# Statistics of the second layer norm by ScalarE: two passes in place of bn_stats, and the squared length worked out of them

**Profiler page.** One profiled execution on the slowest core, in us unless ns is written; L12 is line 12 of the kernel. 1 busy time (PEld: TensorE's weight loads), 2 busy tenths in 40 slices (PEclk: granted clock), 3 DMA queues, 4 the chain that ended last, 5 costly groups with the idle time before them and its releaser, 6 DMA issues.

```text
span 1969.5 us, 29309 instructions
## 1 busy us (share of the span) xinstructions
PE 1907.5 (97%) x8839; PEld 1542.5 (78%) x8839; DVE 1606.4 (82%) x2129; ACT 587.6 (30%) x687; POOL 735.0 (37%) x328
## 2 busy tenths in 40 slices
PE   3999998999999999999999999999999999999998
PEld 3888886777777777777777777777777777777777
DVE  6955777998888888888888888888888888888886
ACT  3134233332232222333223223322332233322321
POOL 3024453433333333333333333333333333333330
PEclk9999998999999999999999999999999999999999
DMA  4103111122222222222222222222222222222211
GB/s 125 44 22 91 34 69 43 64 101 81 85 82 80 83 85 82 79 84 85 85 85 85 80 81 84 85 85 85 85 85 85 85 85 84 80 81 85 83 58 45
DMA packets 46819, 153.51 MB, mean 78 GB/s; under 512 B 5381, under 2 KB 5506, under 8 KB 46410
## 3 DMA queue, kind: packets, MB, share of 16 engines
q1 hardware_dynamic: 46794, 153.17, 23.6%
HBM read 151.87 MB, written 1.28 MB: 78 GB/s over the span
## 4 chain that ended last, share of the span: by engine, by line
PE 92%; DVE 5%; DMA 1%; issue 1%; ACT 1%; DVEq 0%; SPq 0%
PE psum L1363 29%; PE psum L1364 29%; PE psum L1365 29%; PE psum L1424 2%; PE psum L1569 2%; DMA h<-x 1%; DVE work L944 1%; PE psum L1385 1%; DVE h L1211 0%; DVE h L1208 0%; DVE attn L1262 0%; DVE r_lo L924 0%; DVE bn L949 0%; DVE h L1197 0%; DVE r_lo L1051 0%
## 5 line engine op out<-in xcount | busy, mean ns | idle before, releaser
L1313 DVE SCALAR_TENSOR_TENSOR h<-psum,attn,h 125x512 f32<-125x512 f32 x819 | 605.3, 746 | 231.9 <-PE psum L1365 220.5
L1363 PE MATMUL psum<-w_hi,r_hi 128*125 128x512 f32 x1626 | 646.6, 398 | 6.5 <-DVE h L1280 4.4
L1364 PE MATMUL psum<-w_hi,r_lo 128*125 128x512 f32 x1626 | 647.6, 398 | 0.0
L1365 PE MATMUL psum<-w_lo,r_hi 128*125 128x512 f32 x1626 | 644.8, 397 | 0.0
L638 POOL TENSOR_TENSOR t_all<-raw 128x1024 f32<-128x1024 f32 x126 | 305.9, 2428 | 792.3 <-DVE unit_lo L924 669.9
L1363 PEld LDWEIGHTS psum<-w_hi,r_hi 128*125 128x125 f32 x1626 | 303.9, 187 | 86.6 <-issue 4.8
L1365 PEld LDWEIGHTS psum<-w_lo,r_hi 128*125 128x125 f32 x1626 | 302.5, 186 | 78.4
L1364 PEld LDWEIGHTS psum<-w_hi,r_lo 128*125 128x125 f32 x1626 | 302.8, 186 | 76.5
L1365 PE MATMUL psum<-unit_lo,r_hi 128*125 128x512 f32 x882 | 346.4, 393 | 0.0
L1363 PE MATMUL psum<-unit_hi,r_hi 128*125 128x512 f32 x882 | 346.2, 393 | 0.0
L1364 PE MATMUL psum<-unit_hi,r_lo 128*125 128x512 f32 x882 | 344.8, 391 | 0.0
(11 more groups left out here) (193 smaller groups left out, 1295.5 us busy)
## 6 DMA issues: line engine op xcount, KB each, us to landing
raw<-L_ffn_value_weight SPq DMA_DIRECT2D x252, 512.0 KB, 3.7
raw<-L_mix_w_qkv SPq DMA_DIRECT2D x3, 1024.0 KB, 16.3
raw<-L_gnn_Wr_t SPq DMA_DIRECT2D x3, 1024.0 KB, 7.9
raw<-L_gnn_Wl_t SPq DMA_DIRECT2D x3, 1024.0 KB, 5.7
raw<-L_ffn_value_weight SPq DMA_DIRECT2D x2, 1024.0 KB, 4.8
h<-x SPq DMA_DIRECT2D x5, 250.0 KB
xm<-x SPq DMA_DIRECT2D x1, 1250.0 KB
out<-xm SPq DMA_DIRECT2D x5, 250.0 KB
```

Source lines behind the costliest of these rows:

```text
L1313: dve.scalar_tensor_tensor(out=h[:, t, :], in0=bank_at(PAIR_BANK[name])[0:TP, :], scalar=weight(p, kind, t), in1=h[:, t, :], op0=ALU.mult, ...
L1363: pe.matmul(dest, lhs[0], rhs[0], start=start, stop=False, **more)
L1364: pe.matmul(dest, lhs[1], rhs[0], start=False, stop=False, **more)
L1365: return pe.matmul(dest, lhs[0], rhs[1], start=False, stop=stop, **more)
```

**Old kernel.**

| what | value |
|---|---|
| time, median of 3 runs (lowest to highest) | 1971.2 us (1970.58 to 1972.44) |
| the profiled execution: its time, its span | 1971.28 us, 1969.5 us |
| busy over the whole span: TensorE, VectorE, ScalarE, GpSimd | 97%, 82%, 30%, 37% |
| chain that ended last, shares: TensorE, VectorE, ScalarE | 92%, 5%, 1% |
| last graph layer's first `add` by VectorE | starts at 293.53 us |
| TensorE's transposes of the normalised tiles 3 and 4, in the chain | from 328.48 us (1.11 us) and from 335.63 us (0.55 us) |
| the five Relu of the distances by ScalarE, in the chain | from 339.52 us (1.57 us) |
| first pair's products | from 365.70 us |

**Reference program.**

```python
def _layernorm(x, axis=-1, eps=1e-05):
    m = jnp.mean(x, axis=axis, keepdims=True)
    v = jnp.var(x, axis=axis, keepdims=True)
    return (x - m) / jnp.sqrt(v + eps)

def _L0_ffn_ref(x, positions, scales, value_weight, out_W, out_b):      # 625 rows of 512, 128 experts
    diff = x[:, :, None, :] - positions[None, None, :, :]
    distances = jnp.linalg.norm(diff, axis=-1)
    interactions = scales / (distances + 0.1)
    attn = jax.nn.softmax(interactions, axis=-1)
    out = jnp.einsum('btn,btd,nde->bte', attn, x, value_weight)
    return out @ out_W.T + out_b

xn = _layernorm(x, axis=-1)
x = x + gnn(xn, edge_index, ...) + mix(xn[None], ...)[0]     # three graph layers; linear attention
x = x + _L0_ffn_ref(_layernorm(x, axis=-1)[None], ...)[0]
```

**Change tried.** ScalarE takes the statistics of the second norm: one pass over the tile with Copy sums -x/512 (the negated mean), a second with Square and that sum as bias sums the squared deviations, and a square root follows. VectorE's bn_stats and bn_aggr of `stats2` go, and it applies the norm with add and multiply. ScalarE's pass over the normalised tile for `x2_sq` goes; VectorE multiplies the sum of squared deviations twice by the reciprocal of the deviation, for all five tiles at once, behind the norm of the fifth.

```diff
+            def x2_stats_of(i):
+
+                act.wait_ge(x2_ready, i + 1)
+                link(act.activation(act_dump[0:TP, :], xm[:, i, :], ACT.Copy, scale=-1.0 / D,
+                                    accum_out=x2_stats[:, 0, i:i + 1]))
+                link(act.activation(act_dump[0:TP, :], xm[:, i, :], ACT.Square, bias=x2_stats[:, 0, i:i + 1],
+                                    accum_out=x2_stats[:, 1, i:i + 1]))
+                act.activation(x2_stats[:, 2, i:i + 1], x2_stats[:, 1, i:i + 1], ACT.Sqrt, scale=1.0 / D,
+                               bias=ln_eps[:, :]).then_inc(x2_std_ready, 1)
...
                     elif step == "stats2":
-                        ln_std_of(ln_index(1 + LAYERS, i))
+                        x2_stats_of(i)
                     elif step == "norm" and not last:
                         h_hi(l + 1, i)
-                    elif step == "norm2":
-                        act.wait_ge(x2n_ready, i + 1)
-                        act.activation(act_dump[0:TP, :], h[:, i, :], ACT.Square,
-                                       accum_out=x2_sq[:, i:i + 1]).then_inc(x2_sq_ready, 1)
...
-            act.wait_ge(x2_sq_ready, T)
+            act.wait_ge(x2_sq_ready, 1)
...
-                    elif step == "stats2":
-                        dve.wait_ge(x2_ready, i + 1)
-                        ln_stats(ln_index(1 + LAYERS, i), xm[:, i, :])
                     elif step == "norm2":
-                        n = ln_index(1 + LAYERS, i)
-                        dve.wait_ge(var_ready, n + 1)
-                        ln_rstd_of(n)
-                        ln_apply(n, h[:, i, :], xm[:, i, :]).then_inc(x2n_ready, 1)
+                        dve.wait_ge(x2_std_ready, i + 1)
+                        link(dve.reciprocal(x2_stats[:, 3, i:i + 1], x2_stats[:, 2, i:i + 1]))
+                        dve.tensor_scalar(h[:, i, :], xm[:, i, :], x2_stats[:, 0, i:i + 1], x2_stats[:, 3, i:i + 1],
+                                          ALU.add, ALU.mult).then_inc(x2n_ready, 1)
+                        if i == T - 1:
+                            link(dve.tensor_tensor(x2_sq[:, :], x2_stats[:, 1, :], x2_stats[:, 3, :], ALU.mult))
+                            dve.tensor_tensor(x2_sq[:, :], x2_sq[:, :], x2_stats[:, 3, :], ALU.mult)\
+                               .then_inc(x2_sq_ready, 1)
```

More of the change, by code:

```diff
@@ L179, in ln_index @@
     def ln_index(group, i):
[L180 to L185, removed]
+        return group * T + i
+    NLN = (LAYERS + 1) * T
     ctx = ExitStack()
@@ L288, in gps_kernel @@
         q_sum = sb("q_sum", [TP, T, HEADS])
+        x2_stats = sb("x2_stats", [TP, 4, T])
         x2_sq = sb("x2_sq", [TP, T])
@@ L429, in gps_kernel @@
         pos_split = sem("pos_split")
+        x2_std_ready = sem("x2_std_ready")
         x2n_ready = sem("x2n_ready")
```

**Effect.** The kernel needs nearly the same time, 0.24% more.

The changed kernel takes 1975.76 us (1972.32 to 1977.24, 13 runs) beside 1971.2 us for the kernel before, run again with it (13 runs): a ratio of 1.0024, 95% interval 1.0016 to 1.0031. It is slower by 0.24%.

The account below looks back on a forecast made before the run. TensorE was taken to bound the whole span, with the change acting only in the 40 us before the expert loop. Gains and losses by tile summed to -0.2 us, about 1971.0 us, range 1969.6 to 1972.6.

Parts of the forecast that it names:

- what the stretch ahead of the expert loop gains or loses is passed on once, to the loop's start: 40 us before the expert loop: its gain or loss should reach the loop's start once; sum -0.2 us.
- The size of the stretch's gain: Stretch before the expert loop: gains and losses of the five tiles were summed to -0.2 us.
- The path from statistics to reciprocal: Second norm, per tile: two ScalarE passes of 0.72 us plus square root 0.43, about 1.9 us against 1.33, 0.55 longer.
- Tiles 0 to 2: Before the expert loop: tile 0's statistics are early and ScalarE loses its squared-length pass, so these come about 0.5 us sooner.
- Tile 3: Second norm: loses the 0.5 us lead at the reciprocal, but its norm waits for GpSimd's split anyway, which moves up too.
- Tile 4: Last tile before the expert loop: pays the longer path in full, its norm between 0.5 us sooner and 0.4 later.
- TensorE was said to be busy until 335.63 us: Ahead of tile 4's transposes: TensorE was busy until 335.63 us, hiding part of tile 4's longer path.
- The way to slower that the prediction named: Tiles 2 to 4 each pay 0.55 us, +1.7; next twelve products at 0.43 us instead of 0.24, +2.3; near 1975.2 us.

**Why the prediction was wrong.**

The forecast was 1971.0 us, between 1969.6 and 1972.6; measured were 1975.76 us.

- **The step that failed: what the stretch ahead of the expert loop gains or loses is passed on once, to the loop's start.** It put any change of the loop itself at nothing, because none of its instructions is changed. But the change resizes small statistics buffers, so the operands of units 4 to 6, three of the seven split weight blocks that a pair of experts uses, start 160 bytes lower in each partition, and there TensorE runs the loop more slowly: 25.19 us per pair in place of 25.10, from the second pair to the 63rd 5.27 us. This is the main cause. With those operands and GpSimd's sums put back at their old addresses, and all of the change kept, the pair took 25.10 us and the kernel 1970.8 us, 0.9996 of the kernel before (0.9987 to 1.0005); with only the sums put back, 25.19 us and 1976.35 us. Why that place is slower stays open.
- **The size of the stretch's gain: 0.2 us were forecast, 0.84 us came** (70.44 us in place of 71.28 from the last layer's first addition to the first accumulation of expert results). The path from statistics to reciprocal was sized rightly: about 1.9 us forecast, 1.93 measured, against 1.33 before. Tiles 0 to 2 were said to come about 0.5 us sooner; counted from that first addition their norms start 0.82, 0.65 and 0.80 us sooner.
- **Tile 3 was said to lose its lead at the reciprocal and to end just behind GpSimd's split.** So it went: its norm (326.36 to 327.91) starts only 0.46 us sooner, counted from the first addition, and ends 0.28 us behind the split (323.09 to 327.63), which had itself moved up, and so 0.78 us sooner. The Trainium skill's page SBUF — State Buffer, section "SBUF: two separate sides", says that where an instruction of VectorE uses the port pair that it shares with GpSimd, whichever of the two engines starts first holds the pair for its whole instruction and the other blocks. The trace agrees as far as it shows: this norm took 1.55 us, that of tile 2, with GpSimd at rest, 0.55.
- **Tile 4 was given a span from 0.5 us sooner to 0.4 later, of which nearly none was booked.** It paid the longer path in full, as forecast, and its norm started 0.17 us sooner, counted from the first addition. But it too ended just behind GpSimd, 0.28 us behind a subtraction before and 0.29 us now, and that subtraction had moved up; so the norm took 0.58 us in place of 1.17 and ended 0.76 us sooner. This is the term of the stretch that was mis-sized.
- **TensorE was said to be busy until 335.63 us and to hide part of a late tile 4.** The reading of the trace before was right: the norm ended at 335.30, and tile 4's transposes came 0.33 us behind it. After the change TensorE stood idle for 0.52 us ahead of them, as it was done with its earlier products sooner; from 332 to 334 us its granted clock was 1.00 (2.4 GHz), in the kernel before 0.54, so mostly 1.2 GHz. There was nothing to hide: the transposes start 1.04 us sooner, counted from the first addition.
- **The way to slower that the prediction named, near 1975.2 us, came close to the time by luck.** It had tiles 2 to 4 each pay 0.55 us and the twelve products behind tile 4 run at 0.43 us each. No tile's norm came later, those products took 0.23 to 0.25 us each, and the stretch got shorter.

Without the move of the operands the time would have lain in the forecast range, though the stretch's gain was put too small: with the change's instructions and all large buffers at the old addresses the kernel took 1970.67 us, 0.9998 of the kernel before (0.9989 to 1.0007).

**What to carry to other kernels.**

Before costing a change, ask what it does to the allocation: a few bytes added or dropped in small buffers can move every buffer behind them, and a loop of thousands of products can change its pace although none of its instructions did. When engine time grows in code that was not touched, compare addresses first; a gap of unused bytes that restores the old ones is a one-line experiment that separates the change from its placement. A tenth of a microsecond per pass through a loop of 60 outweighs a whole stretch won ahead of it.

**What the runs showed of the hardware.**

The pace of TensorE's products depends on where the operands of units 4 to 6 lie, and not in one direction: 25.10 us per pair at the old place, 25.19 with them 160 bytes lower, 25.05 with them 32 bytes higher (ratio of that kernel 0.9988, 0.9979 to 0.9997). Three placements gave three paces, each repeated to 0.01 us in every kernel that had that placement: the old one in four kernels, two of them with the new code, the other two in two kernels each. The granted clock was 1.00 (2.4 GHz) in the loop of all eight kernels, and the addresses of raw (the loaded weight blocks) and t_all (GpSimd's sums) made no difference in any of them. No rule of alignment follows from three placements. That starts off a multiple of 64 bytes are slow is refuted: the slow and the fast placement, from byte 183328 and from byte 183520, both lie 32 bytes past one.

Products whose own operands had not moved changed too: 15.44 us a pair, 15.36 and 15.35 in the other two placements, all of it in the first 24 of these 66 products. So something else than a product's own reads seems to take part. ScalarE and VectorE write the operands of units 4 to 6 while TensorE reads others; whether their accesses meet is not shown by any run here and stays open. That they overlap in time is not enough: with the operands at the old place, 14 products in a row (the 28th to the 41st of a pair) took 226.7 ns each, though within these 3.17 us ScalarE wrote such an operand for 1.06 us and VectorE another for 1.21; the same 14 took 233.8 ns on average with the operands 160 bytes lower and 231.0 with them 32 bytes higher. The Trainium skill's page SBUF — State Buffer, section "SBUF: two separate sides", says that on the engines' side only the port pair of VectorE and GpSimd contends and that TensorE never waits on anyone. No record here shows a wait of TensorE, and yet 25.05 to 25.19 us per pair were measured for the same products; whatever the cause, an equal pace does not follow from that sentence, and the measurement decides.
